# Second layer's row attention: strided projections, two-bank maxima, sums of exponentials on TensorE and a generated order of steps

## What was changed

- Projections: one step for each of q, k and v instead of two. TensorE writes q and k with a stride of four columns into two banks of PSUM, so that the converting writes into SBUF by ScalarE and VectorE are 1,024 long with a stride of two elements (512 long, stride 16 elements before).
- Maxima: one step for each chunk of 128 rows over up to two banks. The mask is added by TensorE (identity times mask, bf16); VectorE then makes one reduction in place of a plain one and a masked one. One "top" step instead of two.
- Sums of exponentials: VectorE's additions go. In each weighing step TensorE also multiplies the exponentials with 32 columns of ones, four times, on four column tiles of the array. At the end of a head ScalarE copies sums and weighed rows out of PSUM, VectorE takes reciprocals of 128x256 sums, and two matmuls with a selection matrix ("inverse") spread them for the multiplication.
- PSUM: a ring of two places of two banks, two banks for scores, one for weighed rows, one for sums.
- Order: `RowPlan` goes through the steps with assumed costs and puts out the order. The matmuls on spare data ahead of the last denominators and the last output are gone.

```diff
+ROW_KINDS = "qkv"
-ROW_WORK, ROW_SCORES = 4, 2
-ROW_WORK_STEPS = ("project", "max", "top", "denominators", "out")
+ROW_RING, ROW_SCORES = 2, 2
+ROW_WORK_STEPS = ("project", "max", "top", "inverse", "out")
+ROW_QUEUE = 2
+class RowPlan:
...
+    def max(self, n, c):
+        at = self.put(("max", n, c), 0.12 + 0.058 * (c + 1))
+        self.read(self.on_vector(at, 0.15 + 0.134 * (c + 1)))
...
+    def weigh(self, n, c):
+        at = self.put(("weigh", n, c), 0.3 + 0.00125 * (S - P * c))
...
 def row_steps():
-        timed += [(n - 1 + ROW_MAX_FROM + (ROW_MAX_TO - ROW_MAX_FROM) * (i + 0.5) / len(ROW_MAXIMA), ("max", n, i))
-                  for i in range(len(ROW_MAXIMA))]
...
+    while work or scores or weighs or late:
...
+            choices.append((at, 0 if len(weighs) > ROW_QUEUE else 3, "weigh"))
...
+        able = [x for x in choices if x[0] <= plan.now]
+        at, _, kind = min(able, key=lambda x: x[1]) if able else min(choices)
...
-    def heads(x, rows, h, odd):
-        return x[rows, :].rearrange("p (t i) -> p i t", i=H)[:, 8 * h + odd:8 * h + 8:2, :]
+    def heads(x, rows, odd):
+        return x[rows, :].rearrange("p (t h e o) -> p h t e o", h=2, e=4, o=2)[:, :, :, :, odd]
+    def projected(w, odd):
+        return w[HS * odd:HS * odd + HS, :].rearrange("p (h t e) -> p h t e", h=2, e=4)
...
 # ScalarE
+                if kind == "weigh" and i == CH - 1:
+                    act.wait_ge(s_pv, CH * (n + 1))
...
+                    act.activation(dn[:], d_ps[:, 0:S // 4], ACT.Copy).then_inc(s_os, 1)
+                    act.activation(on[n][:], o_ps, ACT.Copy).then_inc(s_os, 1)
 # VectorE
-                    if BANK * x + cols == P * (c + 1):
-                        last = dve.tensor_tensor_reduce(w[:, 0:cols], w[:, 0:cols], K.maskq[:, BANK - cols:], -1.0, BIG,
-                                                        ALU.add, ALU.min, dst)
-                    else:
-                        last = dve.reduce_max(dst, w[:, 0:cols], AX.X, negate=True)
+                    dve.reduce_max(mz[:, n % 2, i, HS:HS + 1], w[:, 0:P * (i + 1)], AX.X, negate=True)\
+                       .then_inc(banks.free[work[s][0]], 1)
-                    dve.tensor_tensor(ps[n % 2][:, P * i:], ps[n % 2][:, P * i:], pr[i][:], ALU.add).then_inc(s_add, 1)
-                    dve.reciprocal(ri[:, a], w[:, 0:BANK // 2]).then_inc(banks.free[work[s][0]], 1)
+                    dve.reciprocal(rd[:], dn[:]).then_inc(s_rd, 1)
+                if kind == "inverse":
+                    w = banks.filled(dve, work[s])
+                    dve.wait_ge(s_os, 2 * n + 2)
+                    dve.tensor_tensor(on[n][:], on[n][:], w[:, 0:BANK], ALU.mult).then_inc(s_on, 1)
 # TensorE
+                        for e in range(H // 2):
+                            a = BANK * (e // 4) + e % 4
+                            last = pe.matmul(w[:, a:a + BANK - 3:4],
+                                             weights[:, P * e:P * e + P], x, start=True, stop=True)
...
+                    pe.matmul(w[:, keys - P:keys], K.identb[:], K.maskq[:, BANK - P:], start=False,
+                              stop=True).then_inc(banks.full[work[s][0]], 1)
...
+                    for j in range(4):
+                        last = pe.matmul(d_ps[32 * j:32 * j + 32, 32 * i:S // 4], ones[:], pr[i][:, j::4],
                                          start=(i == 0), stop=(i == CH - 1))
...
-                    if (n, i) == (NP - 1, 1):
-                        K.keep_warm(pe, 7, bank=ROW_WORK)
-                        last = pe.matmul(w[HS * odd:HS * odd + HS, 0:BANK // 2], ones[:],
-                                         ps[n % 2][:, BANK * i + odd:BANK * i + BANK:2], start=True, stop=True)
+                    for j in range(2):
+                        last = pe.matmul(w[:, j:BANK:2], rw.pick[:, j, :], rd[:], start=True, stop=True)
...
-                    if n == OC - 1:
-                        K.keep_warm(pe, 12, bank=ROW_WORK)
```

More of the change, by code:

```diff
@@ L1127, in row_tile, with __init__, slot, read @@
+ROW_QUEUE = 2
 def row_tile(c, x):
     return max(BANK * x, P * c), BANK * x + BANK
+class RowPlan:
+    def __init__(self):
+        self.steps, self.now = [], 0.0
+        self.vector = self.scalar = 0.0
+        self.ring, self.used = [0.0] * ROW_RING, 0
+        self.tiles, self.scored = [0.0] * ROW_SCORES, 0
+        self.ready = {}
+    def slot(self):
+        return self.ring[self.used % ROW_RING]
+    def read(self, ends):
+        self.ring[self.used % ROW_RING] = ends
+        self.used += 1
+    def put(self, step, cost):
+        self.steps.append(step)
+        self.now += cost
+        return self.now + 0.2
+    def on_vector(self, at, cost):
+        self.vector = max(self.vector, at) + cost
+        return self.vector + 0.06
+    def on_scalar(self, at, cost):
+        self.scalar = max(self.scalar, at) + cost
+        return self.scalar + 0.06
+    def project(self, pair, i):
+        at = self.put(("project", pair, i), 1.8)
+        if ROW_KINDS[i] == "v":
+            done = self.on_scalar(at, 1.0)
+            self.ready["v", pair] = done + 6.0
+        else:
+            done = 0.0
+            for _ in range(2):
+                done = self.on_vector(self.on_scalar(at, 1.0), 1.2)
+            self.ready["qk"[i], pair] = done + (3.0, 0.0)[i]
+        self.read(done)
+    def max(self, n, c):
+        at = self.put(("max", n, c), 0.12 + 0.058 * (c + 1))
+        self.read(self.on_vector(at, 0.15 + 0.134 * (c + 1)))
+    def top(self, n):
+        at = self.put(("top", n, 0), 0.9)
+        done = self.on_scalar(max(at, self.vector + 0.2), 1.0)
+        self.ready["top", n] = done
+        self.read(done)
+    def score(self, n, i):
+        a, b = row_tile(*ROW_TILES[i])
+        at = self.put(("score", n, i), 0.00092 * max(240, b - a))
+        done = self.on_scalar(at, 0.17 + 0.00083 * (b - a))
+        self.tiles[self.scored % ROW_SCORES] = done
+        self.scored += 1
+        self.ready["exp", n, ROW_TILES[i][0]] = done + 0.5
+    def weigh(self, n, c):
+        at = self.put(("weigh", n, c), 0.3 + 0.00125 * (S - P * c))
+        if c == CH - 1:
+            done = self.on_vector(self.on_scalar(at, 1.0), 1.76)
+            self.ready["rows", n] = done
+            self.ready["o", n] = self.scalar
+    def inverse(self, n):
+        at = self.put(("inverse", n, 0), 0.9)
+        done = self.on_vector(at, 0.7)
+        self.read(done)
+        self.ready["on", n] = done
+    def out(self, pair):
+        at = self.put(("out", pair, 0), 3.4)
+        self.read(self.on_vector(at, 0.3))
@@ L1132, in row_steps @@
 def row_steps():
-    timed, lagging = [], []
+    plan = RowPlan()
+    first = [("project", 0, i) for i in range(3)]
+    work = []
     for n in range(NP):
[L1138 to L1148, removed]
-        timed += [(n - 1 + ROW_MAX_FROM + (ROW_MAX_TO - ROW_MAX_FROM) * (i + 0.5) / len(ROW_MAXIMA), ("max", n, i))
-                  for i in range(len(ROW_MAXIMA))]
-        timed += [(n - 1 + ROW_TOP_AT[x], ("top", n, x)) for x in range(2)]
-        timed += [(n + ROW_DENOMINATORS_AT[n == NP - 1][x], ("denominators", n, x)) for x in range(2)]
@@ L1153, in row_steps @@
[L1153 to L1162, removed]
+        work += [("max", n, c) for c in range(CH)] + [("top", n)]
@@ new lines, in row_steps @@
+        if n < OC - 1:
+            work += [("project", n + 1, i) for i in range(3)]
+    scores = [(n, i) for n in range(NP) for i in range(len(ROW_TILES))]
+    weighs, late = [], []
+    for step in first:
+        plan.project(*step[1:])
+    while work or scores or weighs or late:
+        choices = []
+        if weighs:
+            n, c = weighs[0]
+            at = max(plan.ready["exp", n, c], plan.ready["v", n // 2], 0.0 if c else plan.ready.get(("o", n - 1), 0.0))
+            choices.append((at, 0 if len(weighs) > ROW_QUEUE else 3, "weigh"))
+        if scores:
+            n, i = scores[0]
+            if ("top", n) in plan.ready:
+                at = max(plan.tiles[plan.scored % ROW_SCORES], plan.ready["top", n])
+                choices.append((at, 1, "score"))
+        if work:
+            step, at = work[0], plan.slot()
+            if step[0] == "max":
+                at = max(at, plan.ready["q", step[1] // 2], plan.ready["k", step[1] // 2])
+            if step[0] == "top":
+                at = max(at, plan.vector + 0.06)
+            choices.append((at, 2, "work"))
+        if late:
+            step = late[0]
+            need = plan.ready["rows", step[1]] if step[0] == "inverse" else plan.ready["on", 2 * step[1] + 1]
+            choices.append((max(plan.slot(), need), 4, "late"))
+        able = [x for x in choices if x[0] <= plan.now]
+        at, _, kind = min(able, key=lambda x: x[1]) if able else min(choices)
+        plan.now = max(plan.now, at)
+        if kind == "weigh":
+            n, c = weighs.pop(0)
+            plan.weigh(n, c)
+            if c == CH - 1:
+                late.append(("inverse", n))
```

(112 more changed lines are left out.)

66 lines of the change are left out of this document (21 added, 45 removed).

## The program it belongs to

```python
x = L0_attn_x                                                  # (2, 1024, 128)
x = layernorm(x + causal_attention_0(x))                       # 16 heads of 8
x = layernorm(x + latent_attention_and_experts_0(x))
x = layernorm(x + row_attention(x, Wq, Wk, Wv, proj_w, proj_b))  # where the change acts
x = layernorm(x + experts_1(x))

def row_attention(x, Wq, Wk, Wv, proj_w, proj_b):              # h = 16 heads, hs = 64
    q = einsum('bxy,iyk->bxik', x, Wq).reshape(h, b, t, hs)    # a plain reshape: 64 rows of x
    k = einsum('bxy,iyk->bxik', x, Wk).reshape(h, b, t, hs)    # with 16 pieces each make one
    v = einsum('bxy,iyk->bxik', x, Wv).reshape(h, b, t, hs)    # "head" of 1,024 positions
    wei = einsum('hbqd,hbkd->hbqk', q, k) * hs ** -0.5
    wei = softmax(where(causal, wei, -inf))
    out = einsum('hbqk,hbkd->hbqd', wei, v).reshape(b, t, h * hs)
    return out @ proj_w.T + proj_b
```

## Where the time went without the edit

| what | before |
|---|---|
| time, median of 3 (lowest to highest) | 474.99 us (472.13 to 475.85) |
| span of the profiled execution, slowest core (all cores) | 472.7 us (459.6 to 472.7) |
| TensorE matmul busy, whole span | 412.0 us, 87% |
| VectorE busy | 281.8 us, 60% |
| ScalarE busy | 244.7 us, 52% |
| row attention, first matmul to last copy of its output | 320.95 to 428.84 us |
| first score matmul of heads 0, 2, 3 | 340.22, 386.87, 406.24 us |
| first layer's weighing, 640 matmuls on tiles of 32 columns (L690) | 62.3 us busy |

### Profiler output for the unedited kernel

The page is one execution under the profiler, slowest core; times in us unless marked ns, Lnnn a source line. Parts: engine busy times, 40 slices in busy tenths (PEclk is TensorE's granted clock), DMA queues, the critical chain, the costliest instruction groups (busy, mean ns, idle before and its releaser), DMA issues. The chain is left out here.

```text
span 472.7 us, 7398 instructions; the slowest of 8 cores (459.6 to 472.7 us)
## 1 busy us (share of the span) xinstructions
PE 412.0 (87%) x2493; PEld 255.2 (54%) x2493; DVE 281.8 (60%) x736; ACT 244.7 (52%) x473; POOL 92.5 (20%) x136
## 2 busy tenths in 40 slices
PE   5889999999999888867899995986898998997892
PEld 2445555555545644444566563953564554544892
DVE  2389986868437601438777701636678779673533
ACT  1516466766776552344466784548284243323453
POOL 5361001111114221200000001304001366510000
PEclk9899999999999998698899997788589599999798
DMA  6111120100000000001205200962525000000000
GB/s 164 21 24 44 28 61 24 26 6 5 7 7 3 10 6 1 0 1 28 49 23 148 77 5 4 299 197 44 134 44 134 1 1 1 1 1 1 1 1 11
DMA packets 25721, 19.45 MB, mean 41 GB/s; under 512 B 11380, under 2 KB 22452, under 8 KB 25300
## 3 DMA queue, kind: packets, MB, share of 16 engines
q1 hardware_dynamic: 25252, 17.81, 15.0%
q0 software_dynamic: 432, 1.18, 0.9%
HBM read 11.75 MB, written 1.18 MB: 27 GB/s over the span
## 5 line engine op out<-in xcount | busy, mean ns | idle before, releaser
L546 ACT ACTIVATE attn_pr<-psum 128x512 f32<-128x512 f32 (+1 forms) x216 | 112.6, 586 | 51.7 <-PE psum L677 51.3
L605 DVE TENSOR_REDUCE attn_mx<-psum 128x1 f32<-128x512 f32 x128 | 82.6, 685 | 18.4 <-PE psum L665 17.9
L665 PE MATMUL psum<-kpad,qp 128*128 128x512 f32 (+3 forms) x256 | 87.7, 397 | 6.0 <-DMA kpad<-attn_kc 2.4
L677 PE MATMUL psum<-qp,kpad 128*128 128x256 f32 (+3 forms) x320 | 80.8, 340 | 1.8 <-ACT attn_pr L546 1.3
L601 DVE CUSTOM_DVE_ANT_0 psum<-psum,maskq_sb 128x128 f32<-128x128 f32 (+3 forms) x128 | 59.2, 520 | 29.6 <-PE psum L665 29.3
L665 PEld LDWEIGHTS psum<-kpad,qp 128*128 128x128 f32 x256 | 44.3, 191 | 46.5 <-issue 28.7
L677 PEld LDWEIGHTS psum<-qp,kpad 128*128 128x128 f32 x320 | 53.7, 194 | 24.3 <-ACT attn_pr L546 14.2
L690 PE MATMUL psum<-attn_pr,v 128*32 128x256 f32 (+3 forms) x640 | 62.3, 462 | 0.4 <-POOL attn_pr L503 0.2
L503 POOL TENSOR_SCALAR_AFFINE_SELECT attn_pr<-attn_pr 128x512 f32<-128x512 f32 x32 | 20.4, 636 | 85.9 <-ACT attn_pr L546 85.9
L1282 ACT ACTIVATE attn_p<-psum 128x512 f32<-128x512 f32 (+3 forms) x40 | 17.9, 468 | 32.7 <-PE psum L1392 32.6
L510 POOL TENSOR_TENSOR attn_ct<-attn_oe,attn_inv 128x512 f32<-128x512 f32 (+1 forms) x7 | 7.9, 1122 | 124.1 <-ACT attn_inv L563 124.1
(11 more groups left out here) (184 smaller groups left out, 624.5 us busy)
## 6 DMA issues: line engine op xcount, KB each, us to landing
ex_w<-in_w SPq DMA_DIRECT2D x44, 128.0 KB, 3.2
kpad<-attn_kc SPq DMA_DIRECT2D x52, 64.0 KB, 2.0
pick<-in_pick POOLq DMA_DIRECT2D x1, 1024.0 KB
attn_qa<-attn_qa SPq DMA_DIRECT2D x2, 512.0 KB, 4.1
attn_kb<-attn_ka SPq DMA_DIRECT2D x2, 512.0 KB, 4.5
attn_values<-attn_vs SPq DMA_DIRECT2D x2, 512.0 KB, 3.8
ex_w<-attn_values SPq DMA_DIRECT2D x2, 512.0 KB
ex_w<-in_x SPq DMA_DIRECT2D x2, 256.0 KB, 4.4
```

Source lines behind the costliest of these rows:

```text
L546: act.activation(pr[chunk_no[n, c] % RING][:, j:j + heads, a:a + w], tiles[at % TILES][:, 0:heads * w].rearrange("p (j q) -> p j q", q=w), ...
L605: last_read = dve.reduce_max(dst, w[:, 0:heads * keys].rearrange("p (j k) -> p j k", j=heads), AX.X, negate=True)
L665: last = pe.matmul(w[:, keys * h:keys * h + keys], qp[:, job.g, q:q + P], kpad[:, job.g, j + h, BANK * x:BANK * x + keys], start=True, sto ...
L677: last = pe.matmul(tiles[at % TILES][:, job.at(c, h)], kpad[:, job.g, j + h, P * c:P * c + P], qp[:, job.g, job.q0 + a:job.q0 + job.qw], s ...
```

## A guess before measuring

The prediction took TensorE as nearly always busy in the row attention, but below its peak and sometimes waiting for VectorE. Start, middle and end gave 475 - 3 - 2 - 1 = 469 us, range 459 to 481.

## Measured

Change in run time: +4.8%.

The changed kernel takes 498.03 us (median of four, 496.25 to 512.69) against 474.68 us for the kernel before in the same comparison: a ratio of 1.048, 95% interval 1.042 to 1.053. It is slower, by about 23 us.

The account below looks back on a forecast made before the run.

Parts of the forecast that it names:

- the sum for the middle of the stage: Middle of the row attention: about 11 us more TensorE work against 13 us from removed waits and clock, net -2 us.
- TensorE bounds the middle: Middle of the row attention: VectorE's 20.6 us of lost additions shorten the path only where TensorE waited for it.
- the size of the added sums: Middle, TensorE: 256 passes of ones at about half of 0.097 us each, estimated at 12 us.
- the smaller terms of the added work: Middle, TensorE: selection matmuls add about 3 us and 32 mask additions some 2 us.
- the 13 us taken as given back by removed waits and a better clock: Middle of the row attention: removed waits and a TensorE clock nearer to full give -13 us.
- Start and end: Row attention: start -3 us from halved q and k converting writes; end -1 us as late additions go.
- The rival named, 483 us: Middle: TensorE bounds, passes cost 25 us, 5 us given back, about 483 us; slower by over 1% had chance 0.22.

## Afterwards

### Why the prediction was wrong

The forecast was 469 us, a little faster; the kernel took 498 us against 475. The main cause is twofold: sums of exponentials on TensorE, and an order of steps that drains TensorE between heads. With the next head's maxima taken first, and the same work, the row attention fell from 127.8 to 116.6 us; with VectorE's additions put back as well it fell to 103.8 us, where it was 104.8 before the change. So the order cost 11.2 us and the sums 12.8, taken back in this turn. In the other turn the additions gave back only 4.3 us, and the order then 19.8.

The step that failed is the sum for the middle of the stage: 11 us more work on TensorE, against 13 us given back by removed waits and a clock nearer to full. The time in which matmuls ran rose by 20.5 us, from 91.8 to 112.3 (medians of the eight cores, over the whole row attention), and nothing was given back: the time without a matmul rose from 13.3 to 15.5 us, and the time at the lower clock level from 15.4 to 23.9 us.

- **Right: TensorE bounds the middle, and VectorE's relief is worth little by itself.** VectorE's busy time between the first score and the last weighing fell from 59.9 to 29.4 us in the profiled cores, and the stretch grew from 80.6 to 99.0 us.
- **Wrong, the size of the added sums.** The prediction took 256 passes of ones at about half of the 0.097 us of the first layer's matmuls on 32-column tiles, 12 us in all, because their streams are shorter. They took 22.3 us, 0.087 us each. The shorter streams were allowed for about rightly: with contiguous streams, and nothing else changed, the passes took 14.5 us. The comparison with the first layer missed the stride: that layer's four streams read contiguous columns, these read every fourth one. Eight passes of 256 columns took 1.02 us until the next matmul started; with contiguous quarters 0.57 us, and the row attention was 8.3 us shorter. The Trainium skill ("SBUF — State Buffer", section on Door 1) says that SBUF has lines of 16 bytes, and that an access pattern needs at least two hits in each line for full bandwidth. Four float32 columns are 16 bytes, so such a stream has one hit in each line; the pair 1.02 and 0.57 us agrees, though no run here separates the line size from other effects of the stride.
- **Wrong, the smaller terms of the added work.** The mask additions were taken at some 2 us and the selection matmuls at about 3; they were busy for 8.0 and 4.9 us. The run with both causes undone kept them and was no slower than the kernel before, so net of what the change saves elsewhere they don't explain the loss.
- **Wrong, the 13 us taken as given back by removed waits and a better clock.** This was not worked out from a chain, only assumed of an order that is made by a generator. The generator puts scores, and weighing once more than two steps of it wait, ahead of the next head's maxima, so the last of these come last. At the boundary reciprocal, maximum, top step, ScalarE's copy and first score stand one behind the other: 6.2 us from the last sums to the next score, 2.7 us of them without a matmul, and in one such stretch a granted clock of 0.72. With the next head's maxima first, and the same work, the time from one head's weighing to the next head's fell from 24.20 to 21.33 us, both at full clock, and the time without a matmul over the row attention from 15.5 to 9.1 us.
- **Start and end, wrong by little.** The conversions of q and k each fell to half, and the maxima began 2.9 us sooner after the first projection, which is the 3 us forecast. But the way from the first maximum to the first score, with a single top step behind all maxima, grew from 8.1 to 10.4 us, so the first score came only 0.6 us sooner (18.7 us after the first projection, 19.3 before, in the profiled cores). The end, from the last weighing to the output, took 8.9 us after and 8.0 before, where 1 us less was forecast.
- **The rival named, 483 us, had half of the cause.** It priced the passes at 25 us, near the 22.3 measured, and still gave 5 us back; what it lacked is the drained boundary. Its sum is also too low: with its own terms, 24 us of added work less 5, and the forecast's 3 and 1 us saved at start and end, it comes to 490 us.

Why did so little come back with VectorE's additions put back alone, 4.3 us, though TensorE lost 18 us of work? The sums were then late at the boundary, where each wait adds to the chain: the time without a matmul grew by 5.1 us and the time at the lower clock level by 16.5 us, which is worth about 8 us (an estimate, as a pass of 512 columns takes 0.43 us there and 0.24 at full clock). In an order that overlaps heads most of such work lands on the end: doubling the weighing in the kernel before, 16.6 us more, cost 12.3 us, and in the mended order the sums, 18 us more, cost 116.6 - 103.8 = 12.8 us. Most of the rest fell into waits that TensorE had anyway: its time without a matmul fell from 13.3 to 10.1 us in the first case and from 13.5 to 9.1 in the second.

### What to carry to other kernels

Moving work from an idle engine to the one that is full pays only if it also shortens a wait that ends last; here VectorE had the time to spare and TensorE had not. Before matmuls on column tiles are counted as overlapping, compare with a row that has the same stride and the same number format as well as the same shape. When steps are ordered by a greedy plan, look at the boundary between units of work: the long chain that starts the next unit must be taken ahead of throughput work, or it drains the engine that everything waits for.

### What was not expected of the hardware

- A stride of four float32 columns in the moving operand nearly doubled the time of matmuls on 32-column tiles: eight passes of 256 columns took 1.02 us instead of 0.57.
- Contiguous, four tiles came nearer to fourfold than to no gain. Four float32 passes of 512 columns on the full array took 1.81 us to the next start; the same 2,048 columns on four tiles took 0.57 us, a factor of 3.2, and 1.02 us with the stride, a factor of 1.8. The Trainium skill ("TensorEngine Tiling (Array Packing)", section Overview, Theoretical Speedup) gives up to four times for such tiles; this trace does not reach it. A score pass is no measure for this: its operands are in the rounded format (fp32r), and 512 columns take 0.24 us to the next start.
- Writing PSUM with a stride of four columns cost nothing that the trace shows: 16 passes of q's projection took 2.02 us with it and 2.02 us without.
- A boundary between heads did not always lower the clock. In the changed kernel, core 7, one with 2.7 us without a matmul was followed by the lower level for 6.8 us, with 0.63 us for a 512-column score matmul instead of 0.40; after the next, with 2.8 us, the clock stayed at 1.00. With VectorE's additions put back alone, core 1, two boundaries with 4.0 and 4.3 us were followed by the lower level for 10.2 and 6.8 us. What decides it was not settled.
